# Second layer norm, projection and router joined in one block, rows normalised by ScalarE two blocks ahead, the first attention group's operands loaded during the projection

**Profiler page.** One profiled execution on the slowest core, in us unless ns is written; L12 is line 12 of the kernel. 1 busy time (PEld: TensorE's weight loads), 2 busy tenths in 40 slices (PEclk: granted clock), 3 DMA queues, 4 the chain that ended last, 5 costly groups with the idle time before them and its releaser, 6 DMA issues. The chain is left out here.

```text
span 2129.4 us, 32992 instructions
## 1 busy us (share of the span) xinstructions
PE 1814.8 (85%) x10302; PEld 920.4 (43%) x10302; DVE 1440.5 (68%) x4017; ACT 931.2 (44%) x1188; POOL 575.5 (27%) x453
## 2 busy tenths in 40 slices
PE   4999998888865783488999999899999998899997
PEld 3444555455554441122322222223222225677776
DVE  7458885599894896488888888788888852212111
ACT  4014432634320343145766676567666673131221
POOL 4000000399885456600101010111011012222221
PEclk7899999899987996578999999899999999999999
DMA  4200000000001447420303030212112006232320
GB/s 149 100 0 0 0 0 0 1 1 0 1 1 56 138 134 161 111 51 1 67 5 55 18 61 12 39 35 45 28 33 39 1 2 223 84 127 82 122 75 14
DMA packets 67036, 110.37 MB, mean 52 GB/s; under 512 B 15384, under 2 KB 50462, under 8 KB 64080
## 3 DMA queue, kind: packets, MB, share of 16 engines
q1 hardware_dynamic: 61520, 97.35, 17.1%
q0 software_dynamic: 5376, 11.27, 1.6%
HBM read 71.71 MB, written 40.18 MB: 53 GB/s over the span
## 5 line engine op out<-in xcount | busy, mean ns | idle before, releaser
L1890 DVE TENSOR_REDUCE at_peak<-at_pM 128x1 f32<-128x512 f32 (+3 forms) x1152 | 705.2, 657 | 151.4 <-PE at_pM L1757 86.0
L1849 ACT ACTIVATE at_prob<-at_pS 128x1024 f32<-128x1024 f32 (+3 forms) x640 | 541.9, 895 | 291.9 <-PE at_pS L1790 290.1
L1790 PE MATMUL at_pS<-op_q,op_k 128*128 128x512 bf16 (+7 forms) x1280 | 322.5, 369 | 4.3 <-ACT at_prob L1849 1.8
L1805 PE MATMUL at_pO<-at_prob,op_v 128*17 128x512 f32 (+3 forms) x2560 | 299.6, 540 | 24.3 <-POOL at_prob L1716 23.7
L1757 PE MATMUL at_pM<-op_k,op_q 64*128 64x512 bf16 (+3 forms) x1280 | 236.2, 374 | 81.8 <-DVE at_peak L1890 49.5
L1716 POOL TENSOR_SCALAR_AFFINE_SELECT at_prob<-at_prob 128x512 f32<-128x512 f32 x128 | 81.5, 637 | 779.7 <-ACT at_prob L1849 779.5
L1757 PEld LDWEIGHTS at_pM<-op_k,op_q 64*128 64x128 bf16 x1280 | 65.1, 94 | 407.9 <-DVE at_peak L1890 341.5
L1790 PEld LDWEIGHTS at_pS<-op_q,op_k 97*128 97x128 bf16 (+1 forms) x1280 | 95.4, 100 | 143.0 <-ACT at_prob L1849 58.0
L2098 PE MATMUL me_pH<-me_xT,ex_w 128*128 128x320 f32 x512 | 141.3, 437 | 0.6 <-DVE me_xT L2147 0.6
L2108 PE MATMUL me_pO<-ex_w,me_h 128*128 128x256 f32 x640 | 139.7, 379 | 0.6 <-ACT me_h L2129 0.6
L2108 PEld LDWEIGHTS me_pO<-ex_w,me_h 128*128 128x128 f32 x640 | 120.9, 190 | 17.3 <-ACT me_h L2129 1.1
(11 more groups left out here) (234 smaller groups left out, 2556.3 us busy)
## 6 DMA issues: line engine op xcount, KB each, us to landing
ex_w<-in_w SPq DMA_DIRECT2D x16, 1024.0 KB, 8.2
split_rows<-pj_parts SPq DMA_DIRECT2D x32, 384.0 KB, 3.3
op_q<-split_rows SPq DMA_DIRECT2D x96, 128.0 KB, 3.7
op_k<-split_rows SPq DMA_DIRECT2D x96, 128.0 KB, 4.1
moe_in<-ss_empty SPq DMA_DIRECT2D x20, 258.0 KB, 4.3
ex_xe<-moe_in SPq DMA_DIRECT2D x8, 645.0 KB, 4.4
v_padded<-pj_vp SPq DMA_DIRECT2D x32, 136.0 KB, 3.0
op_v<-v_padded SPq DMA_DIRECT2D x8, 544.0 KB, 3.7
```

The costliest lines, as they stand in the source:

```text
L1790: last = nc.tensor.matmul(pS[:, pair, odd, r * P:], k[0:ROWS_OF[odd], s, odd, pair, kt * P:(kt + 1) * P], q[0:ROWS_OF[odd], s, odd, pair, ...
L1805: last = nc.tensor.matmul(pO[32 * h:32 * h + VCOLS, r * P:], v[:, s, kt, h * VCOLS:(h + 1) * VCOLS], prob[:, step % RING, h, r * P:], star ...
L1849: nc.scalar.activation(prob[:, step % RING, pair * 2:pair * 2 + 2, r * P:], pS[:, pair, :, r * P:], ACT.Exp, scale=HD ** -0.5).then_inc(p_ ...
L1890: nc.vector.tensor_reduce(peak[:, pairs[0]:pairs[-1] + 1, odd, qs, ch], pM[:, bank, 0:len(pairs) * width].rearrange("p (r k) -> p r k", r= ...
```

**Timings so far.**

| what | us |
|---|---|
| median of 3 runs | 2129.24 (2125.46 to 2129.44) |
| the profiled execution, its span | 2131.2, 2129.4 |
| first statistics of the projection begin | 679.53 |
| first rotation begins | 696.06 |
| last addition into the logits ends | 816.28 |
| first operation of the router on VectorE begins | 827.07 |
| last operation of the router ends | 848.43 |
| first scatter, first matmul of attention | 849.52, 855.70 |
| two operations in the router's chain, L1430 and L1440 | 5.85, 4.90 |
| GpSimd's two memsets of operand rows, L1464 and L1465 | 6.92 and 6.95, 829.04 to 842.85 |

**Task.**

```python
xn = _layernorm(x)                               # no gamma, no beta
Q, K, V = xn @ Wq + bq, xn @ Wk + bk, xn @ Wv + bv
q_rot = concat([q_even * cos - q_odd * sin, q_even * sin - q_odd * cos])   # and K alike
attn = softmax(where(causal, -inf, Q K^T) / sqrt(16));  out = attn @ V @ Wo + bo

logits = xn @ gate_w.T + gate_b                  # (4096, 8)
idx, top_prob = argmax(softmax(logits)), max(softmax(logits))
pos = cumsum(one_hot(idx), axis=0)[idx] - 1      # place in the expert's buffer
keep = pos < 640
buf[idx, pos] += xn * keep                       # rows scattered to the experts
```

**Change tried.** Projection and router stand in one block with unrolled loops. VectorE still takes the statistics, now three blocks ahead, and makes `rstd` and `shift = -mean * rstd`; ScalarE writes the normalised rows straight into `rows`, from which PE transposes. ScalarE evicts V and the logits, without a bias: `gate_b` is added to all logits once, and `bv` goes through Wo into `bo` with one small matmul. The tables are kept once instead of once for each batch. The operand tiles of side 0 are allocated before the block and get their constant rows from GpSimd at its start; side 1 is allocated after it and gets them from ScalarE at the start of attention. The 25 loads of the first group are issued in thirds behind the stores of blocks 4, 5 and 6. The router's temporaries use the tile `turn` and the PSUM of the projection.

```diff
-            norm_project(nc, sem, inp, res, rows, ident, rowsT, v_pad, logits, places)
             operands = Operands(nc, sem, ahead, rowsT, v_pad)
-            route(nc, sem, logits, rows, scatter_at, places, operands, identb, inp, wo)
+            norm_project(nc, sem, inp, res, rows, ident, rowsT, v_pad, logits, places, operands, scatter_at, wo)
+        operands.add_side()
...
 # SyncE
+                for t, name in ((cos, "c_cos"), (sin, "c_sin")):
+                    sp.dma_start(t[:], inp[name]).then_inc(table_in, 16)
+                operands.load_constants(sp, inp, wo)
                 places.load(sp)
+                first_group = operands.moves(0, 0)
+                for j in range(BLOCKS):
+                    h, bt, i = j % 2, j // PB, j % PB
+                    if j > 0:
+                        sp.wait_ge(stored[1 - h], ((j - 1) // 2 + 1) * 64)
+                        sp.wait_ge(vstored[1 - h], ((j - 1) // 2 + 1) * 64)
+                    sp.nop().then_inc(store_free, 1)
...
+                    if j >= PB:
+                        n = len(first_group)
+                        k = j - PB
+                        if k == 0:
+                            sp.wait_ge(operands.ones, 3)
+                        for dst, src in first_group[k * n // 3:(k + 1) * n // 3]:
+                            sp.dma_start(dst, src).then_inc(operands.g_in[0], 16)
 # GpSimd
+                nc.gpsimd.memset(operands.k[0][one:one + 1, 0], 1.0).then_inc(operands.ones, 1)
+                pool.wait_ge(operands.ones, 1)
+                nc.gpsimd.memset(operands.k[0][0:32, 1], 1.0).then_inc(operands.ones, 1)
+                nc.gpsimd.memset(operands.q[0][0:32, 1], 0.0).then_inc(operands.ones, 1)
 # ScalarE
+                def normalise(n):
+                    act.wait_ge(var_ok, n * 3 + 3)
+                    for s in range(SUB):
+                        tile = n * SUB + s
+                        nc.scalar.activation(rows[:, tile, 0:D], res[:, tile, :], ACT.Identity, scale=rstd[:, n % 2, s:s + 1],
+                                             bias=shift[:, n % 2, s:s + 1]).then_inc(xn_ok, 1)
+                def heads(j, qk):
+                    for s in range(qk * 2, qk * 2 + 2):
+                        act.wait_ge(v_ok, j * SUB + s + 1)
+                        act.nop().then_inc(relay, 1)
+                        nc.scalar.activation(vp[:, j % 2, :, s, :, 0:HD], pV[:, s % 2, 0:D].rearrange("p (g h c) -> p g h c", g=HG, c=HD),
+                                             ACT.Copy)
+                        nc.scalar.activation(logits[:, j * SUB + s, :], pV[:, s % 2, D:D + EXPERTS], ACT.Copy).then_inc(v_left, 1)
+                for j in range(BLOCKS):
+                    if j + 1 < BLOCKS:
+                        turned_rows(j + 1)
+                    act.wait_ge(store_free, j + 1)
+                    first_part(j, 0)
+                    heads(j, 0)
+                    second_part(j, 0)
+                    if j + 2 < BLOCKS:
+                        normalise(j + 2)
+                    if j + 3 < BLOCKS:
+                        root(j + 3)
...
+                    first_part(j, 1)
+                    heads(j, 1)
+                    second_part(j, 1)
 # VectorE
+                for j in range(BLOCKS):
+                    if j + 2 < BLOCKS:
+                        scales(j + 2)
+                    rotate(j, 0)
+                    if j + 3 < BLOCKS:
+                        variance(j + 3)
+                    rotate(j, 1)
...
+                dve.wait_ge(v_left, BLOCKS * SUB + 2)
+                then(nc.vector.tensor_tensor(logits[:], logits[:], places.gate_b[:].unsqueeze(1).broadcast_to((P, TILES, EXPERTS)), ALU.add))
+                then(nc.vector.tensor_reduce(v[:, MX, :], logits[:], AX_X, ALU.max))
...
 # attention, ScalarE
+                nc.scalar.activation(k[1][one:one + 1, 0], k[0][one:one + 1, 0], ACT.Copy).then_inc(operands.ones, 1)
+                nc.scalar.activation(k[1][0:32, 1], ones, ACT.Copy).then_inc(operands.ones, 1)
+                nc.scalar.activation(q[1][0:32, 1], ones, ACT.Copy, scale=0.0).then_inc(operands.ones, 1)
```

More of the change, by code:

```diff
@@ L1042, in _, with norm_project @@
                 rounds(dve, step, first=1)
-def norm_project(nc, sem, inp, res, rows, ident, rowsT, v_pad, logits, places):
+def norm_project(nc, sem, inp, res, rows, ident, rowsT, v_pad, logits, places, operands, scatter_at, wo):
+    TE = TILES * EXPERTS
     with ExitStack() as c:
@@ L1103, in _ @@
[L1103 to L1122, removed]
@@ L1126, in _ @@
+                for h in range(2):
+                    sp.wait_ge(stored[h], BLOCKS // 2 * 64)
+                    sp.wait_ge(vstored[h], BLOCKS // 2 * 64)
             @block.gpsimd
@@ L1130, in _ @@
                     nc.gpsimd.memset(vp[:, h], 1.0).then_inc(padded, 1)
-                pool.nop().then_inc(part2, 2)
[L1132 to L1141, removed]
+                one = SHIFT_AT[0]
+                pool.wait_ge(padded, 2)
+                nc.gpsimd.memset(operands.k[0][one:one + 1, 0], 1.0).then_inc(operands.ones, 1)
+                pool.wait_ge(operands.ones, 1)
+                nc.gpsimd.memset(operands.k[0][0:32, 1], 1.0).then_inc(operands.ones, 1)
+                nc.gpsimd.memset(operands.q[0][0:32, 1], 0.0).then_inc(operands.ones, 1)
+                pool.nop().then_inc(part2, 2)
+                for j in range(BLOCKS):
+                    h = j % 2
+                    for qk in range(2):
+                        n = j * 2 + qk
+                        pool.wait_ge(part0, n + 1)
+                        pool.wait_ge(part2, n + 1)
+                        nc.gpsimd.tensor_tensor(rest[:, qk], r[:, qk], parts[:, h, qk, 0], ALU.subtract).then_inc(rest1, 1)
+                        pool.wait_ge(part1, n + 1)
+                        nc.gpsimd.tensor_tensor(parts[:, h, qk, 2], rest[:, qk], parts[:, h, qk, 1], ALU.subtract).then_inc(part2, 1)
             @block.scalar
@@ L1196, in _ @@
+                act.wait_ge(step, 3)
+                nc.scalar.activation(e, e, ACT.Exp).then_inc(exp_ok, 1)
             @block.tensor
             def _(pe):
-                pe.nop().then_inc(x_ok, 1)
                 def transposes(n):
                     pe.wait_ge(xn_ok, n * SUB + SUB)
-                    pe.wait_ge(x_ok, n + 1)
+                    if n > 0:
+                        pe.wait_ge(x_ok, n)
                     for d in range(DC):
                         for s in range(SUB):
-                            last = nc.tensor.transpose(pT[:, d, s * P:(s + 1) * P], xn[:, s, d * P:(d + 1) * P], ident[:])
+                            last = nc.tensor.transpose(pT[:, d, s * P:(s + 1) * P], rows[:, n * SUB + s, d * P:(d + 1) * P], ident[:])
@@ L1206, in transposes @@
                     last.then_inc(turned, 1)
[L1208 to L1215, removed]
-                                    last = nc.tensor.matmul(pE[:, qk * 2 + eo, :], w[qk][:, d, eo * P:(eo + 1) * P], xT[:, h, d, :],
-                                                            start=d == 0, stop=d == DC - 1)
-                            last.then_inc(p_ok, 1)
-                            if qk == 0 and not (final and h):
-                                transposes(j + 1)
-                            for s in range(qk * 2, qk * 2 + 2):
-                                pe.wait_ge(v_left, (j * SUB + s) * 2 + 1)
-                                for d in range(DC):
-                                    last = nc.tensor.matmul(pV[:, s % 2, 0:D + EXPERTS], xT[:, h, d, s * P:(s + 1) * P], wv[:, d, :],
-                                                            start=d == 0, stop=d == DC - 1)
-                                last.then_inc(v_ok, 1)
@@ L1228, in _ @@
                 transposes(0)
                 pe.wait_ge(w_ok, W_ALL)
-                with pe.Fori(0, BLOCKS // 2 - 1) as jj:
-                    two_blocks(jj, False)
-                two_blocks(BLOCKS // 2 - 1, True)
+                for j in range(BLOCKS):
+                    pe.wait_ge(x_ok, j + 1)
+                    for qk in range(2):
+                        pe.wait_ge(p_left, j * 2 + qk + 1)
+                        for eo in range(2):
+                            for d in range(DC):
+                                last = nc.tensor.matmul(pE[:, qk * 2 + eo, :], w[qk][:, d, eo * P:(eo + 1) * P], xT[:, j % 2, d, :],
+                                                        start=d == 0, stop=d == DC - 1)
+                        last.then_inc(p_ok, 1)
+                        if qk == 0 and j + 1 < BLOCKS:
+                            transposes(j + 1)
+                        for s in range(qk * 2, qk * 2 + 2):
+                            pe.wait_ge(v_left, j * SUB + s + 1)
+                            for d in range(DC):
+                                last = nc.tensor.matmul(pV[:, s % 2, 0:D + EXPERTS], xT[:, j % 2, d, s * P:(s + 1) * P], wv[:, d, :],
```

(101 more changed lines are left out.)

271 lines of the change are left out of this document (81 added, 190 removed).

**Outcome.** Change in run time: -1.5%.

The changed kernel takes 2097.06 us, median of 4 runs (2097.03 to 2097.96), against 2129.34 us of the kernel before on the same chip (2125.46 to 2132.04): a ratio of 0.9851, 95% interval 0.9834 to 0.9868, or 32 us less. The profiled execution took 2097.07 us with a span of 2095.3 us.

The account below looks back on a forecast made before the run. The prediction took VectorE to set the projection's pace before and PE to become its limit. From 2129.2 us it took 24 for the projection and 18 for the way to the first scatter, giving 2087; it predicted 2088 us, range 2076 to 2104.

Parts of the forecast that it names:

- PE becomes the limit at 12.3 us a block, and the projection wins 24 us: Projection: VectorE's work falls to about 11 us a block, below PE's 12.0; blocks shorten from 15.94 us, 24 us won.
- The sum: Projection: 8 x (15.94 - 12.3) = 29 us at most, less 5 us, gives 24 us.
- The normalising removed: Projection: a 3.19 us group leaves VectorE, with four evictions of 0.42 us and small additions, some 5 us a step.
- Five us are lost at the tables and by loads beside the stores: Projection: first rotation still waits for tables, and loads join stores in blocks 4 to 6, filling DMA queues; 5 us off.
- The way from the last logits to the first scatter falls by 18 us: Router: store drain of about 11 us and held VectorE operations go; 33 us falls to about 15, 18 us won.
- Loading the first attention group early saves nothing further: Start of attention: PE waits 14.12 us for GpSimd's masking behind 32 scatters, so the earlier first matmul gains nothing.
- The way it could have come out slower: Projection: ScalarE's longer in-order list leaves nothing overlapped, 21.8 us a block, 2158 us in total; chance of slower 0.02.

**Why the prediction was right in its total and wrong in steps.**

The forecast was 2088 us, within 2076 to 2104; the kernel takes 2097.06 us, so it gained 32 us where 41 were expected. The main causes of the gain are two, each shown by undoing it alone. VectorE, whose list set the pace of the projection before (busy 55.84 of 60 us), lost the normalising and the evictions: with the normalising alone put back on VectorE the kernel took 2113.88 us, 16.8 more. The evictions were not put back alone. And the router no longer waits for the last stores: with the router alone in a block of its own it took 2106.37 us, 9.3 more.

That the total fell into the range is in part luck. The projection won 12.6 us where 24 were forecast, and attention, which the forecast left alone, gave 6.7 us back.

**PE becomes the limit at 12.3 us a block, and the projection wins 24 us.** This is the step that failed, in its limit and in its sum. The block fell from 15.94 us only to 13.07 us, and the projection, from its first statistics to the last logits, only by 12.6 us. PE, busy 11.57 us of such a block, was not the limit. The limit was a chain in which the subtraction for k took 3.20 us instead of 1.23 us, as it now starts 0.02 us behind a GpSimd subtraction of 2.13 us and waits it out; ScalarE's cast, its eviction of V and the logits behind that cast, PE's next two products and the rotation follow, and the next subtraction. VectorE's load was not the limit either, though it was busy 55.96 of 60 us: in the last block but one it was busy 10.04 of 13.07 us, as the statistics were over, and the block was no shorter. With one operand of each subtraction read from PSUM, it no longer waited, the projection was 7.6 us shorter and the kernel took 2089.40 us, 7.7 less. With ScalarE's evictions ahead of the casts the projection was 7.8 us shorter, but there the subtraction was not held either (1.23 us), so no run tells how much ScalarE's order costs by itself.

The sum missed in two terms of like size. A block of 13.07 instead of 12.3 us makes 6 us of the miss. The other 8 us are the count: the sum took the difference of the blocks eight times, which stands for 8 x 15.94 = 127.5 us before. From the first rotation to the last logits the kernel before took only 120.2 us, as its last two blocks took 13.4 and 10.1 us. The changed kernel took 105.1 us, close to 8 x 13.07 = 104.6, since its blocks did not get shorter at the end. So even with the block time as measured the sum would have given 23 us, and the stretch won 15.1.

The normalising removed had itself been read as 3.19 us, a time that already held a wait for GpSimd: the same group took 1.38 us in the first block. In the variants that changed what VectorE or ScalarE do, a hold of this kind moved to another instruction: to the normalising (3.24 us) where that was put back, to a scaling of 4 elements (2.04 us) with one operand in PSUM. So subtracting the held time of an instruction overstates what its removal gives.

**Five us are lost at the tables and by loads beside the stores.** Too large, and for another reason. The blocks in which the loads are issued took 12.97 and 13.06 us, and 12.96 and 13.07 us without the loads, so the loads cost nothing there. What was lost is 2.5 us at the start: the first rotation comes 19.0 us after the first statistics instead of 16.5 us. In the trace GpSimd's memsets, moved there, hold two scalings of 4 elements for 3.44 and 3.02 us, and ScalarE's table load of 1.28 us now comes behind the first of them. No run took the memsets away.

**The way from the last logits to the first scatter falls by 18 us.** Right in mechanism, slightly off in size: 33.2 to 17.0 us, 16.3 us won. The wait for the stores, 10.79 us before, is gone: the router starts 0.13 us after the last eviction, and 12.9 us after it with the router in a block of its own. The two instructions held for 5.85 and 4.90 us are gone too; in their place GpSimd's last subtractions hold two instructions for 1.67 and 2.34 us.

**Loading the first attention group early saves nothing further.** Right. The first matmul of attention moved by 32.7 us, from 855.70 to 823.05 us, and the first scatter by 27.2 us, but the masking stands behind 32 scatters, and PE's wait for it grew from 14.12 to 19.18 us. With all loads issued at the end of the block, the first matmul came 18.7 us later, the first scatter 4.8 us and the first product with V 4.6 us. The total was 2102.43 us (2095.45 to 2104.74), 5.4 more, much of it within that spread. The issue of the 25 loads ends there at 825.4 us, 1.7 us ahead of the first scatter, and keeps the block open until then.

**What the sum left out.** Attention took 6.7 us less from its first scatter to its last negated maximum (888.3 to 881.6 us), and without that the total would have been some 2104 us, at the edge of the range. Some 3 us of it follow from the operand tiles being separate for the two sides: the kernel before with that alone took 2125.53 us, a ratio of 0.9981 (0.9972 to 0.9991), and 884.9 us for the stretch. A window of 20 us in which PE's clock was granted at 0.83 in all three traces with the old tiles shows 1.00 in that trace and in all six of the changed kernel and its variants. Moving the code by 16 instructions did not change the total (ratio 1.0001; 887.5 us for the stretch). What makes the rest, and why the tiles matter to the clock, stays open.

**The way it could have come out slower,** ScalarE's longer list leaving nothing overlapped at 21.8 us a block, did not occur: a block took 13.07 us and ScalarE was busy 37.96 of 60 us. Its list still had a part in the chain, as PE waited 1.5 us a block for its evictions.

**What to carry to other kernels.**

When work is taken off a full engine, add up what stays with the holds that the new order will bring, not with the times of undisturbed instructions: here VectorE and GpSimd subtractions that read only SBUF stood in each other's way for 2 us a block, and reading one operand from PSUM took that away. A list that is 93% busy need not be the limit: look for a block in which part of that engine's work is missing, and see whether the block gets shorter. Multiply a block's gain by the number of blocks only after looking at the first and the last of them. Before loading something earlier, look at what else its first user waits for; here the masking stood behind 32 scatters, and a first matmul 0.7 us behind the first scatter was worth no more than one 14.6 us behind it. Where a block's end waits for stores that the next computation doesn't need, put that computation in the same block, as that alone was worth 9 us.

**What the runs showed of the hardware.**

- A VectorE instruction on 4 elements a partition can take 2.04 to 3.44 us when it starts beside a long GpSimd instruction, and about 0.17 us when it does not. The page SBUF — State Buffer of the Trainium skill, under Who interferes with whom, names tensor_scalar among the instructions that can take the pair of ports shared with GpSimd; the trace agrees, as the scaling of 3.44 us started at 683.24 us and ended 0.02 us after a memset of GpSimd.
- The order decides who waits: the same k subtraction took 3.20 us when started 0.02 us behind GpSimd's, and 1.23 us when started 0.90 us ahead, where GpSimd's took 2.31 instead of 2.13 us.
- The kernel before spread over 2125.3 to 2132.9 us in its runs, the changed one over 2097.03 to 2097.96 us. In one 20 us window of attention PE's granted clock was 0.83 of full speed in two traces of the kernel before and in one with its code moved, and 1.00 in all seven traces with separate operand tiles for the two sides.
